# Adjacency in chunks of two steps instead of four in a masked attention layer

## The diff under test

A chunk has two steps instead of four, so `CW` falls from 256 to 128 columns per quarter, a contiguous piece of an adjacency row from 1,024 to 512 bytes, and each `raw` buffer from 16 KB to 8 KB per partition. There are 16 chunks per block. A chunk is packed by two ScalarE instructions and transposed by one VectorE instruction, of the same shapes as before (a whole chunk now, a half before). The load of chunk c+2 still waits for the packing of chunk c. The block's loads and store of `x`, `k` and `out` stand after chunk 7 of 16, where they stood after chunk 5 of 8.

```diff
-    CHUNK_STEPS = 4
+    CHUNK_STEPS = 2
     CHUNKS = STEPS // CHUNK_STEPS
     CW = N // QUADS // CHUNKS
-    HALF = CW // 2
...
-        packed = sb("packed", [P, 2, GROUPS, HALF], INT8)
+        packed = sb("packed", [P, 2, GROUPS, CW], INT8)
...
-                if n == 1:
+                if n == 0:
                     sp.wait_ge(adj_packed, CHUNK_STEPS)
                     load_adj(0, 2, 0)
...
-                for c0 in range(first, 6, 2):
+                for c0 in range(first, 8, 2):
                     loads(i, c0)
...
-                loads(i, 6)
+                for c0 in range(8, CHUNKS, 2):
+                    loads(i, c0)
...
-            def pack(n_c, slot, p):
-                half, part = p // 2, p % 2
+            def pack(n_c, slot, part):
+
                 g = GROUPS // 2
                 if part == 0:
-                    wait(act, mask_ready, n_c - CHUNK_STEPS + 2 * (half + 1))
-                nc.scalar.activation(packed[:, half, g * part:g * (part + 1), :],
-                                     raw[slot][:, g * part:g * (part + 1), HALF * half:HALF * (half + 1)],
+                    wait(act, mask_ready, n_c - CHUNK_STEPS)
+                nc.scalar.activation(packed[:, slot, g * part:g * (part + 1), :], raw[slot][:, g * part:g * (part + 1), :],
                                      ACT.Sign).then_inc(adj_packed, 1)
...
-                        slot = 1 - s // CHUNK_STEPS
+                        c = s // CHUNK_STEPS + 1
                         if s % CHUNK_STEPS == 0:
-                            act.wait_ge(adj_loaded[slot], (LOAD // TURN) * (n0 + (TURN if slot else 2 * TURN)))
-                        pack(n0 + (s // CHUNK_STEPS + 1) * CHUNK_STEPS, slot, s % CHUNK_STEPS)
+                            act.wait_ge(adj_loaded[c % 2], (LOAD // 4) * (n0 + 4 * (c // 2 + 1)))
+                        pack(n0 + CHUNK_STEPS * c, c % 2, s % CHUNK_STEPS)
...
-            def transpose_mask(n_c, half):
-                dve.wait_ge(adj_packed, n_c + 2 * (half + 1))
-                wait(dve, masked, n_c - CHUNK_STEPS + 2 * (half + 1))
+            def transpose_mask(n_c, slot):
+                dve.wait_ge(adj_packed, n_c + CHUNK_STEPS)
+                wait(dve, masked, n_c - CHUNK_STEPS)
...
-                    q = s % CHUNK_STEPS
-                    if q == 0:
-                        transpose_mask(n_c, 1)
                     masks(n, n_c, s)
                     low(n - 1, (s - 1) % EB)
-                    if q == CHUNK_STEPS - 1 and not (isinstance(n, int) and n == TOTAL - 1):
-                        transpose_mask(n_c + CHUNK_STEPS, 0)
+                    if s % CHUNK_STEPS == CHUNK_STEPS - 1 and not (isinstance(n, int) and n == TOTAL - 1):
+                        transpose_mask(n_c + CHUNK_STEPS, s // CHUNK_STEPS % 2 ^ 1)
```

More of the change, by code:

```diff
@@ L369, in _ @@
                     square(n + AHEAD)
[L370 to L381, removed]
+                c = n // CHUNK_STEPS + 1
+                if n % CHUNK_STEPS == 0:
+                    act.wait_ge(adj_loaded[c % 2], LOAD * (c // 2 + 1))
+                pack(CHUNK_STEPS * c, c % 2, n % CHUNK_STEPS)
                 x_high(n)
@@ L428, in split @@
                                         k_place(h)[:, at:at + HK], ALU.subtract).then_inc(split_lo, 1)
-            def transpose_mask(n_c, half):
-                dve.wait_ge(adj_packed, n_c + 2 * (half + 1))
-                wait(dve, masked, n_c - CHUNK_STEPS + 2 * (half + 1))
-                nc.vector.transpose(mask[:, half].rearrange("p r b -> p (r b)").bitcast(INT32),
-                                    packed[:, half].rearrange("p g w -> p (g w)").bitcast(INT32))\
+            def transpose_mask(n_c, slot):
+                dve.wait_ge(adj_packed, n_c + CHUNK_STEPS)
+                wait(dve, masked, n_c - CHUNK_STEPS)
+                nc.vector.transpose(mask[:, slot].rearrange("p r b -> p (r b)").bitcast(INT32),
+                                    packed[:, slot].rearrange("p g w -> p (g w)").bitcast(INT32))\
                   .then_inc(mask_ready, 2)
             def masks(n, n_c, s):
-                half, pair = s % CHUNK_STEPS // 2, s % 2
+                slot, pair = s // CHUNK_STEPS % 2, s % CHUNK_STEPS
                 dve.wait_ge(exp_done, n + 1)
-                dve.wait_ge(mask_ready, n_c + 2 * (half + 1))
+                dve.wait_ge(mask_ready, n_c + CHUNK_STEPS)
                 both = ex[:, s % EB, :].rearrange("p (a n) -> p a n", a=STEP)
                 nc.vector.scalar_tensor_tensor(
-                    both, mask[:, half, :, STEP * pair:STEP * (pair + 1)].rearrange("p n a -> p a n"), 0.0,
+                    both, mask[:, slot, :, STEP * pair:STEP * (pair + 1)].rearrange("p n a -> p a n"), 0.0,
                     both, ALU.is_gt, ALU.mult).then_inc(masked, 1)
@@ L525, in _ @@
                 n_c = n // CHUNK_STEPS * CHUNK_STEPS
-                if n >= CHUNK_STEPS and n % CHUNK_STEPS == 0:
-                    transpose_mask(n_c, 1)
                 masks(n, n_c, n)
@@ L532, in _ @@
                     sum_squares(n + AHEAD)
-                if n == 1:
-                    transpose_mask(0, 1)
                 if n % CHUNK_STEPS == CHUNK_STEPS - 1:
-                    transpose_mask(n_c + CHUNK_STEPS, 0)
+                    transpose_mask(n_c + CHUNK_STEPS, n // CHUNK_STEPS % 2 ^ 1)
             def turn(i, m0):
```

## The computation

```python
Qn = _cos_normalize(features @ Wq.T)
Kn = _cos_normalize(features @ Wk.T)
att = jnp.where(adj > 0, Kn @ Qn.T, NEG)
att = jax.nn.softmax(att, axis=1)
prop_fea = att @ features            # rows without a neighbour keep their features
prop_fea = adj_mask * prop_fea + (1.0 - adj_mask) * features
x = _layernorm(x + 0.5 * prop_fea + 0.5 * features)
```

## Where the time went without the edit

| what | value |
|---|---|
| device time, median of 3 (lowest to highest) | 2113.49 us (2111.49 to 2113.52) |
| the profiled execution: time, span | 2111.78 us, 2110.0 us |
| TensorE busy | 2076.5 us (98%) |
| VectorE busy | 1549.7 us (73%) |
| ScalarE busy | 1579.6 us (75%) |
| DMA packets, mean rate | 286867, 147 GB/s |
| time of the packets, as a share of 16 engines' span | 70.4% |

### One profiled run, no edit

One profiled execution on the slowest core, in us unless ns is written; L12 is line 12 of the kernel. 1 busy time (PEld: TensorE's weight loads), 2 busy tenths in 40 slices (PEclk: granted clock), 3 DMA queues, 4 the chain that ended last, 5 costly groups with the idle time before them and its releaser, 6 DMA issues.

```text
span 2110.0 us, 36505 instructions
## 1 busy us (share of the span) xinstructions
PE 2076.5 (98%) x11904; PEld 1191.1 (56%) x11904; DVE 1549.7 (73%) x1903; ACT 1579.6 (75%) x1727; POOL 131.8 (6%) x122
## 2 busy tenths in 40 slices
PE   6999999999999999999999999999999999999997
PEld 4777655555555555555555555555555555555554
DVE  5777777768676786867768686776867777686765
ACT  5777777777777777777777777777777777777774
POOL 3454100000000000000000000000000000000000
PEclk9999999999999999999999999999999999999999
DMA  9777777767677685776867668677676777776770
GB/s 207 191 187 184 155 155 141 153 140 147 142 144 153 132 171 120 145 158 131 169 123 166 138 127 169 127 161 142 145 145 132 157 140 150 142 148 141 144 146 10
DMA packets 286867, 310.09 MB, mean 147 GB/s; under 512 B 12016, under 2 KB 275184, under 8 KB 286832
## 3 DMA queue, kind: packets, MB, share of 16 engines
q1 hardware_dynamic: 286832, 309.64, 70.4%
HBM read 297.53 MB, written 12.06 MB: 147 GB/s over the span
## 4 chain that ended last, share of the span: by engine, by line
issue 90%; PE 7%; DMA 1%; DVE 1%; SPq 0%; POOL 0%; ACT 0%; POOLq 0%; DVEq 0%
PE acc L590 2%; PE acc L637 1%; PE acc L635 1%; PE acc L633 1%; DMA xt<-x_t 1%; DMA raw<-adj 1%; PE acc L604 0%; PE sc L619 0%; PE sc L618 0%; PE sc L617 0%; SPq L169 0%; DVE ex L442 0%; POOL rn L268 0%; DVE pl L448 0%; ACT packed L323 0%
## 5 line engine op out<-in xcount | busy, mean ns | idle before, releaser
L656 PE MATMUL acc<-xc,ph 128*128 (+1 forms) x3840 | 1273.8, 379 | 0.0
L657 PE MATMUL acc<-xc,pl 128*128 (+1 forms) x3840 | 1046.7, 273 | 0.0
L442 DVE SCALAR_TENSOR_TENSOR ex<-mask,ex 128x1024 f32<-128x1024 int8 x512 | 628.7, 1228 | 496.5 <-ACT ex L335 494.3
L335 ACT ACTIVATE ex<-sc 128x1024 f32<-128x1024 f32 x512 | 525.1, 1026 | 450.3 <-PE sc L619 449.6
L656 PEld LDWEIGHTS acc<-xc,ph 128*128 128x128 f16 x3840 | 375.7, 98 | 453.6 <-ACT acc_s L352 2.1
L448 DVE TENSOR_TENSOR pl<-ex,ph 128x1024 f16<-128x1024 f32 x512 | 623.6, 1218 | 0.0
L323 ACT ACTIVATE packed<-raw 128x1024 int8<-128x1024 int32 x512 | 542.0, 1059 | 5.2 <-DVE mask L433 5.2
L330 ACT CAST ph<-ex 128x1024 f16<-128x1024 f32 x512 | 531.8, 1039 | 6.8 <-DVE ex L442 6.8
L657 PEld LDWEIGHTS acc<-xc,pl 128*128 128x128 f16 x3840 | 375.8, 98 | 93.9
L617 PE MATMUL sc<-kk,qh 128*128 (+1 forms) x1024 | 388.4, 379 | 2.9 <-DVE kk L427 2.9
L619 PE MATMUL sc<-kk,ql 128*128 (+1 forms) x1024 | 388.6, 379 | 0.0
(11 more groups left out here) (62 smaller groups left out, 527.3 us busy)
## 6 DMA issues: line engine op xcount, KB each, us to landing
raw<-adj SPq DMA_DIRECT2D x512, 512.0 KB, 8.1
x_row<-x SPq DMA_DIRECT2D x96, 128.0 KB, 8.7
out<-y SPq DMA_DIRECT2D x64, 128.0 KB, 8.7
xt<-x_t SPq DMA_DIRECT2D x15, 512.0 KB, 10.9
y<-x SPq DMA_DIRECT2D x32, 128.0 KB, 2.7
k_split<-acc_s SPq DMA_DIRECT2D x14, 256.0 KB, 8.0
kk<-k_split SPq DMA_DIRECT2D x14, 256.0 KB, 8.7
xt<-x_t SPq DMA_DIRECT2D x2, 256.0 KB, 4.4
```

The costliest lines, as they stand in the source:

```text
L335: nc.scalar.activation(ex[:, s % EB, :], sc[:, (s + 1) % 2].rearrange("p a n -> p (a n)"), ACT.Exp, scale=1.0 / SCALE ** 2).then_inc(exp_d ...
L442: nc.vector.scalar_tensor_tensor(both, mask[:, half, :, STEP * pair:STEP * (pair + 1)].rearrange("p n a -> p a n"), 0.0, both, ALU.is_gt, ...
L656: nc.tensor.matmul(acc[:, t, :], ph[:, slot, cols], x_both, start=(first and u == 0), stop=False)
L657: last = nc.tensor.matmul(acc[:, t, 0:D], pl[:, slot, cols], x_hi_u, start=False, stop=(last_step and u == STEP - 1))
```

## A guess before measuring

TensorE was taken to bound the kernel, with the steady part unmoved; the start summed to minus 3 plus 4 us, called no net change. Likeliest time 2115 us, range 2105 to 2190 us.

## On the chip

About level: a run takes 0.19% less time than it did.

The kernel after takes 2108.74 us (median of 20 runs, 2106.34 to 2110.36), the kernel before 2112.94 us (20 runs beside it). The ratio is 0.9981 with a 95% interval of 0.9975 to 0.9987: 0.19% faster, some 4 us. The profiled execution of after took 2107.81 us, its span is 2106.0 us against 2110.0 us.

A forecast was written before the change was run, and what follows sets the result against it.

The forecast's parts named there:

- no change (within 0.2%): Whole kernel: time stays within 0.2% of the kernel before, chance 0.46, against faster 0.16 and slower 0.38.
- The steady part should not move: Steady part: TensorE stays the bound, as 1 MB lands in 6.8 us plus some 0.5 us, within 8.2 us.
- A half chunk frees ScalarE some 3 us sooner: Start: ScalarE, which stood 8.56 us for the whole first chunk until 19.89 us, is released some 3 us sooner.
- The second chunk, wanted at step 0, costs 4 us, so no net change: Start: second chunk, queued behind x and x_t, wanted at step 0 rather than 2; plus 4 us against minus 3.
- The feared rise of the first block's share to 0.9: First block: the DMA share rises from 0.76 to about 0.9.
- the feared wait: Start: second chunk, behind x and x_t, is needed at step 0 rather than step 2, counted as plus 4 us.
- About 60 ns for a 512-byte packet, 0.9 of the DMA capacity: Adjacency loads: about 60 ns per 512-byte packet, 155 GB/s in a burst, 6.8 us for 1 MB, about 0.9 of capacity.
- The straight line: Packet cost: line through 84 ns at 1 KB and 228 ns at 4 KB, giving about 60 ns for 512 bytes.
- a small packet costs nearly as much as a large one, 2310 us: Adjacency loads: 75 ns a packet, 0.8 us more for each of 256 chunks, near 2310 us; slower overall had 0.38.

## Review

### Why the prediction was right or wrong

The prediction was 2115 us, a little slower, with no change (within 0.2%) as the likeliest case. The kernel became 0.19% faster, with an interval of 0.13 to 0.25%: just inside that case in size, but clearly on the other side of it than the 2115 us. The main cause is the start: a first chunk of 1 MB instead of 2 MB landed at 15.04 us instead of 19.89 us, and the transfers that followed kept up with it. With this start undone inside the changed kernel (2 MB wanted first), it took 2110.87 us instead of 2108.74 us, and its trace ran 2.2 us later from the fifth step of the first block on; two pairs of runs that differ in this alone are both 0.0012 of the time, 2.5 us, apart.

- "The steady part should not move": right. From the fifth to the 28th step of the first block both kernels took 144 us, and TensorE was busy 300.00 of 300.00 us between 300 and 600 us.
- "A half chunk frees ScalarE some 3 us sooner": the mechanism was right. ScalarE was freed 4.85 us sooner, the first exponential came 3.24 us sooner, and 2.4 us of that lasted to the fourth step. What was left of the 4.85 us went into a wait of 2.68 us for the third projection (matrix products that make q and k), which then held the first Sign.
- "The second chunk, wanted at step 0, costs 4 us, so no net change": this is the step that failed. It cost nothing. The first Sign (the ScalarE operation that packs the adjacency) of the second chunk ran at 25.44 us with no wait: its DMAs went out at 14.55 us, behind only 1 MB of adjacency, and between 22 and 26 us the DMA share was down to 0.23. The feared rise of the first block's share to 0.9 did not come either (0.74). When the kernel before got the same early half chunk but kept its four-step chunks, the feared wait did appear (3.59 us), and later one of 1.04 us for `x_t`: the DMA share stood at 1.00 between 20 and 60 us there, at 0.71 in the changed kernel. There the 2 MB of the next chunk went out while the wanted half was still on its way, where the changed kernel had nothing more to send until 24.94 us. This explanation is argued from the traces; no run changed the size of the following chunk alone.
- "About 60 ns for a 512-byte packet, 0.9 of the DMA capacity": mis-sized. It was 40.8 ns, half of the 82.9 ns of a 1 KB packet, and 1 MB was through in about 5 us, not 6.8 us. The straight line was drawn through two stretches with different mixtures of loads: between 2 and 6 us only one load, of 512 KB of `x_t`, has pieces of 4 KB, so the 228 ns taken from there is not the time of such a packet. No fixed cost of a packet shows. By the Trainium skill, "DMA: Bandwidth & Descriptors", section "Specifications", 512 bytes is the smallest transfer for line rate. The trace agrees in that the rate did not fall from 1,024 to 512 bytes: 213 to 234 GB/s in a burst of 512-byte pieces, 221 GB/s before.
- The rival "a small packet costs nearly as much as a large one, 2310 us" fell with that: 75 ns was assumed, 40.8 ns measured.

What stays open is the rest, some 1.5 us of the 4, for which the prediction had no term. In the two traces it is one projection in front of the fifth step: in the kernel before it ran in 3.42 us at the lower level of TensorE's clock (granted clock 0.50 between 44 and 46 us, after TensorE had stood idle for 2.52 us), in the changed kernel in 1.97 us at full clock. It began 2.43 us sooner, and with these 1.45 us that makes the 3.88 us by which the fifth step came sooner. The changed kernel had its low clock some 8 us earlier, around 36 us. None of the six other traces has this projection at the lower level, so a part of it can be this one execution's. But over many timed runs the mean granted clock was 0.9958 in the changed kernel (20 runs) and 0.9951 in the kernel before (56 runs, beside the experiments), which is worth up to 1.5 us of 2110 us (an estimate, with each run's clock known to 0.001). What moves the low clock was not tried. Two Signs in each of steps 2 and 3 in place of one, as the kernel before has them, are the other candidate: added to the changed kernel they gave 2108.71 us and moved its 28th exponential by 0.4 us; with 2 MB wanted first as well, no difference to before was left (2111.75 us, ratio 0.9989 to 1.0007). That fits up to 1 us for the Signs, but the intervals of the single runs do not separate it from none.

### What to carry to other kernels

Where a busy engine bounds the steady part, look at the first wait for a large transfer and at all that stands behind it in the queue: here a smaller first piece alone, with chunks of 2 MB behind it, gave no gain clear of the noise (ratio 0.9993, 0.9984 to 1.0002), and 0.19% with chunks of 1 MB behind it. Deep prefetch can have a price at the start, as its bytes share the queue with other loads (`x_t` landed after 10.9 us with 2 MB chunks, after 5.7 us with 1 MB). Moving one wait in program order is not enough when another engine's in-order list (here a mask transpose ahead of a normalisation) waits for the same data: with the wait moved behind the splits alone the kernel before took 0.9997 of its time.

### What the runs showed of the hardware

- With nearly all packets at 512 bytes, one took 40.8 ns on average, and with nearly all at 1,024 bytes 82.9 ns. Adjacency DMAs of 256 KB, issued four at a time, landed 4.5 us after their issue (median over the run), those of 512 KB after 8.1 us.
- The other loads on the same queue became quicker at the same size: `x_t` landed after 5.7 us instead of 10.9 us (median), `x_row` after 3.7 us instead of 8.7 us.
- The half chunk alone landed at 17.97 us in the kernel with four-step chunks and at 15.04 us in the changed kernel, though the same bytes stood ahead of it; the second projection had waited 1.06 us for `x_t` there before that. The reason was not found.
- The landing of the weights moved from one execution to another (first matrix product at 4.7 to 6.3 us), which is as large as the effects that were looked for; so single traces do not size effects of 1 to 2 us, and the timed runs have to bear them out.
- A projection of eight fp32 matrix products took 1.97 us at full clock and 3.42 us where the granted clock stood at 0.50 for most of it. The idling of TensorE just before was the same 2.52 us in a run where this projection stayed at full clock.
